# Taking the first RMS norm's factor from the layer norm's variance, and squaring f32 data directly

## The edit

`stats` gets two options. With `f1_out` the layer norm's statistics also give the first RMS norm's factor, from the variance v that they hold and the factor r = (v + 1e-5)^-1/2: v·r·r is the mean square of the layer norm's output, and Ln and Exp of it give the factor f1, which takes v's place in the tile mr. The cast of xi to bf16, the eight squares, the eight ones-matmuls, and the Ln and Exp of the first RMS norm are left out. The second RMS norm keeps its squares and sums, but squares xi (f32) directly, without the cast into xb.

```diff
@@ -288,8 +288,9 @@
                   reads=src_slots, writes=[sl_xb[bi]])
             return sl_xb[bi], xb_t[bi]
 
-        def stats(xbslot, xb_tile, kind, si):
+        def stats(xbslot, xb_tile, kind, si, sq_src=None, f1_out=None):
             xb_ap = lambda k: xb_tile[:, k * NT:(k + 1) * NT]
+            sqs, sq_ap = (xbslot, xb_ap) if sq_src is None else sq_src
             bank_m = None
             if kind == "ln":
                 bank_m = p.next_bank()
@@ -301,8 +302,8 @@
                 for j in range(2):
                     k = batch * 2 + j
                     p.op("scalar", lambda e, k=k, j=j:
-                         e.activation(xsq_t[j][:, :], xb_ap(k), AF.Square),
-                         reads=[xbslot], writes=[sl_xsq[j]])
+                         e.activation(xsq_t[j][:, :], sq_ap(k), AF.Square),
+                         reads=[sqs], writes=[sl_xsq[j]])
                     mms.append((ones_bf[:, :], xsq_t[j][:, :], (sl_xsq[j], sl_ones)))
                 p.mm_group(bank_q, mms, start=(batch == 0), stop=(batch == KD // 2 - 1))
             r_sl, r_ap = sl_rs[si], rs_t[si][:, :]
@@ -316,6 +317,16 @@
                      reads=[mr_sl, sl_consts], writes=[r_sl])
                 p.op("scalar", lambda e: e.activation(r_ap, r_ap, AF.Exp, scale=NEG_HALF),
                      reads=[r_sl, sl_consts], writes=[r_sl])
+                if f1_out is not None:
+                    f1sl, f1ap = f1_out
+                    p.op("vector", lambda e: e.tensor_mul(f1ap, mr_ap, r_ap),
+                         reads=[mr_sl, r_sl], writes=[f1sl])
+                    p.op("vector", lambda e: e.tensor_mul(f1ap, f1ap, r_ap),
+                         reads=[f1sl, r_sl], writes=[f1sl])
+                    p.op("scalar", lambda e: e.activation(f1ap, f1ap, AF.Ln, bias=EPS_RMS),
+                         reads=[f1sl, sl_consts], writes=[f1sl])
+                    p.op("scalar", lambda e: e.activation(f1ap, f1ap, AF.Exp, scale=NEG_HALF),
+                         reads=[f1sl, sl_consts], writes=[f1sl])
                 return r_sl, r_ap, mr_sl, bank_m
             else:
                 p.op("scalar", lambda e: e.activation(r_ap, bank_q.ap, AF.Ln, bias=EPS_RMS),
@@ -468,21 +479,18 @@
                       x_kview(src_ap, t0, NT), reads=src_sl, writes=[xisl])
                 xbs, xbt = load_xb(src_ap, src_sl, t0, bi)
                 xi_ap = lambda k, bi=bi: xi_t[bi][:, k * NT:(k + 1) * NT]
-                r_sl, r_ap, mr_sl, bank_m = stats(xbs, xbt, "ln", bi)
+                r_sl, r_ap, mr_sl, bank_m = stats(
+                    xbs, xbt, "ln", bi, f1_out=(sl_mr[bi], mr_t[bi][:, :]))
                 ln_apply(lambda k: (xi_ap(k), (xisl,)), r_sl, r_ap, bank_m,
                          lambda k: (xi_ap(k), xisl))
-                xbs2 = sl_xb[bi]
-                p.op("scalar", lambda e, bi=bi: e.copy(xb_t[bi][:, :], xi_t[bi][:, :]),
-                     reads=[xisl], writes=[xbs2])
-                r1_sl, r1_ap, _, _ = stats(xbs2, xb_t[bi], "rms", bi)
                 reg_z1[bi].turn()
                 z1sl = reg_z1[bi].slot(f"z1_{c}")
                 z1_ap = lambda k, bi=bi: z1_t[bi][:, k * NT:(k + 1) * NT]
                 for k in range(KD):
-                    p.op("vector", lambda e, k=k:
+                    p.op("vector", lambda e, k=k, bi=bi:
                          e.scalar_tensor_tensor(z1_ap(k), xi_ap(k), t_n1[:, k:k + 1],
-                                                r1_ap, ALU.mult, ALU.mult),
-                         reads=[xisl, r1_sl, sl_vec["n1"]], writes=[z1sl])
+                                                mr_t[bi][:, :], ALU.mult, ALU.mult),
+                         reads=[xisl, sl_mr[bi], sl_vec["n1"]], writes=[z1sl])
                 prev_h = sl_h
                 reg_g.turn(); reg_b.turn()
                 sl_g = [reg_g.slot(f"g{c}_{m}") for m in range(KD)]
@@ -527,9 +535,8 @@
                 p.op("vector", lambda e, bi=bi: e.tensor_add(xi_t[bi][:, :], xi_t[bi][:, :],
                                                              h_t[:, :]),
                      reads=[xisl] + sl_h, writes=[xisl])
-                p.op("scalar", lambda e, bi=bi: e.copy(xb_t[bi][:, :], xi_t[bi][:, :]),
-                     reads=[xisl], writes=[xbs2])
-                r2_sl, r2_ap, _, _ = stats(xbs2, xb_t[bi], "rms", bi)
+                r2_sl, r2_ap, _, _ = stats(None, xb_t[bi], "rms", bi,
+                                           sq_src=(xisl, xi_ap))
                 for k in range(KD):
                     p.op("vector", lambda e, k=k, c=c:
                          e.scalar_tensor_tensor(z2_ap(k, c), xi_ap(k), t_n2[:, k:k + 1],
```

## The computation

```python
def _layernorm(x, axis=-1, eps=1e-5):
    m = jnp.mean(x, axis=axis, keepdims=True)
    v = jnp.var(x, axis=axis, keepdims=True)
    return (x - m) / jnp.sqrt(v + eps)
def rmsnorm(x, w):                       # EPS = 1e-06
    return x * jax.lax.rsqrt(jnp.mean(x * x, axis=-1, keepdims=True) + EPS) * w
def _L0_attn_ref(x, ...):
    h_in = rmsnorm(x, n1_w)
    gates = jax.nn.sigmoid(jnp.einsum('bld,de->ble', h_in, Wg) + bg)
    cands = jnp.tanh(jnp.einsum('bld,de->ble', h_in, Wc) + bc)
    x = x + mingru_scan(gates, cands)    # h[t] = g*h[t-1] + (1-g)*c
    f_in = rmsnorm(x, n2_w)
    ff = (silu(f_in @ W1) * (f_in @ W3)) @ W2
    return x + ff
x = x + 0.5 * ffn(_layernorm(x))         # 1024 -> 4096 -> 4096 -> 4096 -> 1024
x = x + _L0_attn_ref(_layernorm(x), ...) # the stage that the change touches
x = x + 0.5 * ffn(_layernorm(x))
```

## Where the time went without the edit

| | |
|---|---|
| time, median of two runs | 6833.64 us (6409.76 and 7257.53) |
| time of the profiled execution | 6232.96 us |
| its span, slowest core | 6231.4 us (cores: 6174.8 to 6231.4) |
| busy | PE 5786.0 us (93%), ACT 837.8 (13%), DVE 602.7 (10%), POOL 382.9 (6%) |
| granted TensorE clock, mean | 0.959 |
| 2600 to 3000 us (part A), per 100 us | PE 44.45, 41.60, 45.44, 35.73 us busy; DVE 36.20, 40.12, 29.64, 39.44; ACT 37.91, 31.29, 39.99, 34.91 |
| granted clock in the same four stretches | 0.64, 0.65, 0.65, 0.61 |

### One profiled run, no edit

The page is one execution under the profiler, slowest core; times in us unless marked ns, Lnnn a source line. Parts: engine busy times, 40 slices in busy tenths (PEclk is TensorE's granted clock), DMA queues, the critical chain, the costliest instruction groups (busy, mean ns, idle before and its releaser), DMA issues.

```text
span 6231.4 us, 62655 instructions; the slowest of 8 cores (6174.8 to 6231.4 us)
## 1 busy us (share of the span) xinstructions
PE 5786.0 (93%) x26368; PEld 2589.1 (42%) x26368; DVE 602.7 (10%) x823; ACT 837.8 (13%) x1204; POOL 382.9 (6%) x710
## 2 busy tenths in 40 slices
PE   6999999999999999343699999999999999999999
PEld 2444444444444444111244443444444444444444
DVE  2100100011000000133211113100100021000000
ACT  2111110011101010133210102110101011011010
POOL 1100000011000000000010101100000011000000
PEclk8999999999999999666799999999999999999999
DMA  4533433455434445413246464543433555344445
GB/s 63 87 76 75 81 75 76 90 104 85 79 75 75 79 77 98 96 34 56 48 75 129 78 126 74 84 79 75 81 75 75 107 90 88 75 75 79 76 75 113
DMA packets 171522, 507.47 MB, mean 81 GB/s; under 512 B 36080, under 2 KB 48368, under 8 KB 132336
## 3 DMA queue, kind: packets, MB, share of 16 engines
q0 software_dynamic: 117792, 444.64, 40.8%
q1 hardware_dynamic: 53456, 58.82, 3.8%
HBM read 906.06 MB, written 33.55 MB: 151 GB/s over the span
## 4 chain that ended last, share of the span: by engine, by line
PE 83%; DMA 10%; DVE 3%; SPq 1%; issue 1%; ACT 1%; DVEq 0%; ACTq 0%; POOL 0%; POOLq 0%
PE pb L159 83%; DMA xt<-xdram 4%; DMA xt<-xin 3%; DMA xb<-xdram 2%; SPq L146 1%; DVE xt L442 1%; ACT xsq L304 1%; DVE hB L521 1%; DVE tf L333 0%; DMA poolB<-p_aw 0%; DVEq L117 0%; ACTq L117 0%; DMA poolC<-p_h 0%; DMA poolA<-p_h 0%; DVE z1B L483 0%
## 5 line engine op out<-in xcount | busy, mean ns | idle before, releaser
L159 PE MATMUL pb<-A,poolA 128*128 128x512 bf16 x9216 | 1991.8, 379 | 5.2 <-DMA poolA<-p_h 5.2
L159 PEld LDWEIGHTS pb<-A,poolA 128*128 128x128 bf16 x9216 | 902.2, 98 | 1094.6 <-issue 9.1
L159 PE MATMUL pb<-A0b,poolC 128*128 128x512 bf16 x4608 | 996.7, 379 | 4.2 <-DMA poolC<-p_h 4.2
L159 PE MATMUL pb<-A1b,poolC 128*128 128x512 bf16 x4608 | 997.5, 380 | 1.4 <-DMA poolC<-p_h 1.4
L159 PEld LDWEIGHTS pb<-A0b,poolC 128*128 128x128 bf16 x4608 | 451.2, 98 | 549.4 <-issue 6.9
L159 PEld LDWEIGHTS pb<-A1b,poolC 128*128 128x128 bf16 x4608 | 451.4, 98 | 547.1 <-issue 5.3
L159 PE MATMUL pb<-zf,poolA 128*128 128x512 bf16 x2048 | 450.3, 383 | 10.1 <-DVE xt L442 5.6
L159 PE MATMUL pb<-z,poolB 128*128 128x512 bf16 x2048 | 444.8, 380 | 14.2 <-DMA poolB<-p_aw 14.2
L159 PE MATMUL pb<-zfb,poolC 128*128 128x512 bf16 x2048 | 447.9, 381 | 5.9 <-DVE zfb L338 3.7
L415 ACT ACTIVATE A<-pb,t_t 128x512 bf16<-128x512 f32 x256 | 176.4, 689 | 1569.2 <-PE pb L159 1569.1
L442 DVE SCALAR_TENSOR_TENSOR xt<-pb,t_s3h,xt 128x512 f32<-128x512 f32 x64 | 48.1, 751 | 3076.5 <-PE pb L159 2670.6
(11 more groups left out here) (69 smaller groups left out, 1352.6 us busy)
## 6 DMA issues: line engine op xcount, KB each, us to landing
poolA<-p_h POOLq DMA_DIRECT2D x128, 1024.0 KB, 8.7
poolC<-p_h POOLq DMA_DIRECT2D x128, 1024.0 KB, 8.9
poolA<-p_w POOLq DMA_DIRECT2D x128, 256.0 KB, 4.4
poolB<-p_aw POOLq DMA_DIRECT2D x128, 256.0 KB, 4.4
poolC<-p_w POOLq DMA_DIRECT2D x128, 256.0 KB, 4.4
poolA<-p_w POOLq DMA_DIRECT2D x16, 1024.0 KB, 11.1
xdram<-xt SPq DMA_DIRECT2D x64, 256.0 KB, 4.4
xt<-xdram SPq DMA_DIRECT2D x64, 256.0 KB, 5.6
```

What stands on the lines that cost most here:

```text
L159: ins = self.nc.tensor.matmul(bank.ap, l, r, start=(start and i == 0), stop=(stop and i == n - 1))
```

## Expected

The prediction took each attention chunk as one serial chain with TensorE mostly idle: 13.7 - 3.4 = 10.3 us per chunk, 41 for four, plus 3.6, about 45 us off 6231.4, so 6187 us, range 6150 to 6390.

## On the chip

Change in run time: -0.72%.

| | before | after |
|---|---|---|
| median of all executions | 6612.97 us (6222.78 to 7348.38, 26) | 6479.27 us (6177.92 to 7255.71, 27) |
| ratio of the compared executions | | 0.9928, interval 0.9899 to 0.9957 |
| median of the compared executions | | 6189.46 us |
| profiled execution: span, slowest core | 6231.4 us | 6235.8 us |
| medians of the dies in it, with granted clock | 6211.1 (0.961), 6200.6 (0.961) | 6218.0 (0.955), 6157.0 (0.965) |

The kernel became 0.72% faster: at 6189.46 / 0.9928 = 6234 us that is 45 us, with an interval of 27 to 63.

A forecast was written before the change was run, and what follows sets the result against it.

The forecast's parts named there:

- The gap that goes, 13.7 us per chunk: Attention stage, first normalisation: VectorE's idle 13.72 us before z1 disappears in each of four chunks.
- The two multiplies that come ahead of the subtractions, 3.4 us per chunk: VectorE, layer norm: two multiplies waiting for Exp push four subtractions back; first layer-norm multiply starts 3.4 us later per chunk.
- The new Ln and Exp cost nothing: ScalarE, first normalisation: the new Ln and Exp are covered by the layer-norm writes.
- The second norm's cast counts in the last chunk only, 3.6 us: Second normalisation: cast removal gains nothing in three chunks, hidden by the next xb transfer; 3.6 us in the last.
- f32 squares cost a few tenths of a microsecond more: Second normalisation: squaring f32 instead of bf16 costs a few tenths of a microsecond in all.
- The strongest way to the other side: 128 gate matmuls run at 1.2 GHz, doubling 29.43 us: four times +29 us, giving 6305 us; held unlikely.
- The sum, about 45 us or 0.7%: Whole kernel: 41 us from four chunks' first norm plus 3.6 us from the last chunk's second cast; 0.7% faster.
- The time, 6187 us with 6390 as the upper end: Whole kernel: about 45 us off the profiled span of 6231.4 gives 6187 us, range 6150 to 6390.

## Review

### Why the prediction was right in its sum and wrong in its time

The main cause of the measured gain is that the first RMS norm's own pass over the data left the serial chain of each of the four attention chunks. In the kernel before, VectorE stood idle for 13.72 us ahead of z1, the first norm's output, while ScalarE cast xi and eight squares and ones-matmuls took turns; in the kernel after, it goes on to z1 at once. A chunk's own work fell from 88.70 to 78.38 us, and with this part of the change alone it fell to 78.41.

- **The gap that goes, 13.7 us per chunk.** Right: the stretch from the first layer-norm multiply to z1 went from 22.48 to 8.83 us.
- **The two multiplies that come ahead of the subtractions, 3.4 us per chunk.** Right: 3.25 us in the second chunk of one core, 3.43 us in the mean of all. With the multiplies issued behind the first four subtractions, 2.05 us of the mean went away: that much was VectorE standing in order behind a wait, the rest the multiplies' own time.
- **The new Ln and Exp cost nothing.** Right: they ended at 2709.21, and z1 began at 2718.91.
- **The second norm's cast counts in the last chunk only, 3.6 us.** Right. Removing it alone changed a chunk's work from 88.70 to 88.56 us and the stretch after the last chunk from 20.11 to 16.43 us. Three casts in its place added 11.04 us to that stretch and nothing to a chunk. The reason given, that the next chunk waits for its xb transfer of about 22 us, held; that z2, the second norm's output, ends before the transfer does was not needed for it. With three casts z2 ended 5.1 us in the mean after the next chunk's first matmul, and the chunk's work was 78.20 us against 78.38, since nothing in the next chunk waits for z2.
- **f32 squares cost a few tenths of a microsecond more.** A small miss: two squares take 1.15 us from either type. The Trainium skill, "ScalarE: Activation LUTs", section "What ACT_TABLE_LOAD costs", says that an activation takes the same time per element for both types; the trace agrees.
- **The strongest way to the other side: without the first norm's matmuls ahead of them, all 128 gate matmuls of a chunk run at 1.2 GHz, which costs four times 29 us.** It did not come. TensorE's idle time before the gate matmuls grew from 8.82 to 22.23 us, but from the first of them to the first scan it took 31.8 us in the mean, against 31.9 before. In the 10 us around their start the granted clock was 0.50 of full, the 1.2 GHz level, in both kernels, and at their first matmul it was 0.50 in all 32 chunks of either kernel. The engine was at the lower level already when they began, so the longer idle time took nothing more. The Trainium skill, "TensorE: Matmul & The Clock Gate", section "HAM oscillation — how this bites in real kernels", says that a burst of matmuls after a long enough idle gap starts at the reduced clock; the trace agrees, for both gaps.
- **The sum, about 45 us or 0.7%.** Right: 4 x 10.32 + 3.68 = 45.0 us of work, part A 45.2 us shorter, ratio 0.9928 (0.9899 to 0.9957).
- **The time, 6187 us with 6390 as the upper end.** The step that failed is the term from which the 45 us were taken, the 6231.4 us of one profiled execution. The 26 executions before run from 6222.78 to 7348.38 us with a median of 6612.97, so this term lay at their lower end, 382 us under their median. The median of the 27 executions after is 6479.27 us. The upper end did not make up for it: at 6390 us it lay below both of the other times at hand, 6409.76 and 7257.53. The forecast 6187 us is met by the executions that the ratio compares, whose median is 6189.46 us. Of the 134 us between the two medians about 45 are the change's, by the ratio and by part A; the rest lies in the scatter of the executions (6222.78 to 7348.38 us before, 6177.92 to 7255.71 after), and no run here shows that the change acts on it.

Argued and not shown: whether the order of the multiplies is worth anything to the whole kernel. With the two multiplies behind the first four subtractions a chunk's work fell by 2.1 us, but the gap that the xb transfer fills was 2.5 us longer in that run, part A took 404.5 us against 405.1, and the ratios to the kernel before, 0.9904 (0.9854 to 0.9954) and 0.9928 (0.9899 to 0.9957), overlap.

### What to carry to other kernels

If an RMS norm follows a layer norm directly, its factor can be had from the statistics at hand; what that is worth is the idle time of the engine that waits for it in the serial chain (13.7 us per chunk here), less what the new instructions hold back on an engine that works in order (3.25 us). Before a gain is claimed for lighter work, look at what the next stage waits for: the same 3.6 us cast was worth its full time in the last chunk, where z2 was waited for, and nothing in the other three, where the next chunk waited for a transfer and not for z2. Set a forecast's time by the spread of all times at hand, and the gain by the trace.

### What the runs showed of the hardware

- Eight cores with the same instructions differ by much more in transfers than in work. In one execution of the kernel after, a chunk's work is 77.3 to 79.6 us over all cores, the gap that the transfers fill 19.6 to 28.8 us. Part A so runs from 397.2 to 414.4 us.
- The first matmuls of part B need weights whose load waits, by the trace, for the last accumulating transfer into DRAM as well as for z2. In the kernel with the multiplies behind the subtractions this transfer came last on core 5: it ended at 2979.39 us and z2 at 2979.11. The chain of waits there (start, us, what):

```profile
2963.36 16.03 DMA xdram<-xiB
...
2980.00 4.72 DMA poolB<-p_aw
```

On that core a faster second norm would bring nothing more, as the transfer would still end when it does.
